# Moving four VectorE jobs between the slots of a hand-ordered audio tower: two statistics and two groups of attention limits

## The chip, the cores and the metric

The kernel runs on one core of a Trainium2 chip. A core has five engines with instruction streams of their own: TensorE (PE, matmuls; PEld is its weight load), VectorE (DVE), ScalarE (ACT), GpSimd (POOL) and SyncE (SP, which here only issues DMAs). They meet through semaphores. SBUF is the working memory, PSUM the memory into which TensorE writes. The metric is the device time of one execution in microseconds (us); lower is better.

## What is computed

The input x is 32 recordings of 80,000 samples. Each becomes 626 frames of 128 coefficients (a windowed MDCT), and on each recording's 626x128 matrix the reference does:

```python
h = mdct(x)                                            # 32 x 626 x 128
xn = layernorm(h)
local = merge(local_attn(heads(xn,Wq1), heads(xn,Wk1), heads(xn,Wv1), 5)) @ Wo1.T + bo1   # keeps the 5 largest scores of a row
glob = merge(softmax_attn(heads(local,Wq2), heads(local,Wk2), heads(local,Wv2))) @ Wo2.T + bo2
r = xn + glob
h = h + (r - mean(r)) / sqrt(var(r) + 1e-5) * gamma + beta
n = layernorm(layernorm(h)) * ln_g + ln_b              # the block normalises its normalised input once more
xa = n @ attn_w.T + attn_b + layernorm(h)
out = h + gelu(mlp_expert(xa) @ next_w.T + next_b)     # 128 -> 512 -> 128, exact gelu
```

Both attentions have 4 heads of 32. For local attention VectorE finds the eight largest scores of each row (MAX8) and from the fifth and sixth a limit; for global attention it finds the maximum. These limits, as rows appended to the transposed operands, are subtracted inside a second matmul that computes the scores transposed, so ScalarE can take the exponential at once.

## The kernel before

The kernel is a software pipeline over recordings. An iteration has two phases, X and Y, of 20 slots each; X0 to X19 and Y0 to Y19 name them here. A slot is one tile of scores: one of five row tiles (four of 128 rows, one of 114) by one of four heads. In X the slots are the first (local) attention of recording j, in Y the second (global) attention of recording j-1. The slot's score matmuls (L572, L573) write one of two PSUM buffers, so the scores of slot k can't start until VectorE has reduced slot k-2: `pe.wait_ge(scores_free, ...)`. VectorE reduces them at L800 (MAX8, writes `top`, X) or at L803 (`tensor_reduce`, writes `most`, Y).

Beside that the slots carry a second stream, the transposed scores of an earlier phase (L586, 25 tiles through three PSUM banks called `ring`), their exponential on ScalarE (L713, writes `prob`), for local attention a mask on VectorE (L850), the products with the values and with ones (L606, L610), a copy to `stage` (ACT L723), and a reciprocal and a product (DVE L864, L869). A third stream is "units", single pieces of the other layers, placed by the table `UNITS`: (name, recording offset, part). The unit `rows2` part 1 transposes the last row tile's limits (PE L640) and copies them to `limit_row` (ACT L412), after which SP sends them to the stack; `wo2` is the output projection, whose copy `xf` GpSimd adds to the residual (L985, writes `hh`); `turn_n` transposes the twice normalised rows `nrm` (PE L635).

Jobs of VectorE that belong to no unit stand in the table `JOBS`, by phase and slot. Within a slot VectorE does, in this order: the reduction of the slot's scores, the jobs, the masks, the reciprocals and products, and the subtractions `lo` (L894) of the units. The jobs are:

- `limits1` (offset, part): ten small instructions (L825 to L843) that turn `top` into limits; part 0 is the first four row tiles, part 1 the fifth.
- `limits2`: two instructions (L841, L843) on `most`.
- `stats_h`, `stats_hh`, `stats_h2`: five `bn_stats` (L881) each, of the MDCT rows, of the residual `hh`, and of its normalised sum `h2` (the trace names it `h`).

GpSimd has one long program an iteration: it adds the bias to the last output rows (L1016), normalises the MDCT rows, adds the finished output (L1021), then computes `hh` (L985), waits for `stats_hh`, takes some twelve steps of mean and inverse deviation (L938 to L956), scales (L961, L989), forms `h2` (L993), waits for `stats_h2`, takes the same steps again and two scalings (L961), the last of which writes `nrm`. So two of VectorE's jobs lie in the middle of GpSimd's chain:

```python
def residual(it, off):
    ...
    pool.tensor_tensor(hh[:], xf[:], hxp_t[:, 1], ALU.add).then_inc(hh_ready, 1)
    norm(it, off, 1, norm_step[1], 0)      # waits for stats_hh
    ...
    pool.tensor_tensor(h2[:], xf[:], hxp_t[:, 0], ALU.add).then_inc(h2_ready, 1)
```

VectorE waits for `hh_ready` and `h2_ready` before the two jobs, and everything behind them on VectorE waits too. At Y0 ScalarE does both exact gelus (`gelus`, L744 and L747) with a table load before and one after.

Of the kernel before, what the change touches and what calls it, by code (L numbers as in the profile page):

```python
# [65 lines left out]
class Plan:  # L66
# [12 lines left out]
        X: {  # L79
            0: [("mdct", 1, 0)],  # L80
            1: [("mdct", 1, 1)],
            2: [("rows2", -2, 1)],
            4: [("turn_n", -3, 0)],
            5: [("turn_n", -3, 1)],
            6: [("mix", -3, 0)],
# [44 lines left out]

    JOBS = {
        X: {
            3: [("stats_h", 1, 0)],
            15: [("limits1", 0, 0)],
            19: [("limits1", 0, 1)],
        },
        Y: {
            0: [("gelus", -3, 0)],
            11: [("stats_hh", -2, 0)],
            15: [("limits2", -1, 0)],  # L140
            17: [("stats_h2", -2, 0)],
            19: [("limits2", -1, 1)],
        },
    }

# [939 lines left out]
```

## Time and profile before

| | us |
|---|---|
| median of 3 runs | 2966.74 (2966.38 to 2972.26) |
| the profiled execution | 2967.65 |
| its span in the trace | 2965.6 |
| PE busy | 2663.4 (90%) |
| DVE busy | 2158.2 (73%) |
| ACT busy | 1717.4 (58%) |
| POOL busy | 1192.2 (40%) |
| mean granted TensorE clock | 0.934 |

The busy figures say which engine is nearest to its limit, not which wait ends last at a place. For that the timeline of one iteration is read engine by engine: an entry has its start, its length, the engine, the line and what is written from what, and in brackets the idle time before it and who ended it. The trace lists consecutive instructions of one kind as one entry with "xN". TensorE's granted clock has two levels in the trace, 1.00 (2.4 GHz) and 0.50 (1.2 GHz); a stretch of windows shows their mean.

### The profile page before, as it was taken

The page shows a single profiled execution, that of the slowest core. Times are in us where ns is not written, and L with a number is a line of the kernel's source. Part 1 is how long each engine was busy: PE and PEld are TensorE (multiplying, and loading weights), DVE is VectorE, ACT ScalarE, POOL GpSimd, SP SyncE. Part 2 cuts the span into 40 slices and gives each one's busy share as a digit, 9 for nine tenths or more (in the row PEclk, how much of TensorE's full clock was granted, in tenths as well). Part 3 has the DMA queues.
Part 4 walks back from the last instruction along what each step waited for, and adds up shares of the span by engine and source line. Part 5 has one row for each costly group of instructions (what it writes and reads, how often), then busy time and mean ns, then how long its engine had stood idle before and what let it go on. Part 6 is the DMA issues. An engine that isn't in the chain of part 4 may idle for free.

```text
span 2965.6 us, 69575 instructions
## 1 busy us (share of the span) xinstructions
PE 2663.4 (90%) x26322; PEld 1994.2 (67%) x26322; DVE 2158.2 (73%) x3794; ACT 1717.4 (58%) x3390; POOL 1192.2 (40%) x2059
## 2 busy tenths in 40 slices
PE   4788999999999999999999999998999999999875
PEld 3466766677776677677667667676777766776653
DVE  2678777777877777787777788777778777777630
ACT  1344666665566666556666565666556666655543
POOL 3114333344533344553334454333445433443323
PEclk6789999999999999999999999999999999999987
DMA  2222333233233323223332323332332333222120
GB/s 70 66 69 75 80 80 86 75 79 83 75 85 80 83 73 82 79 73 85 88 79 75 82 75 80 84 88 70 83 79 73 85 80 85 73 75 66 41 53 30
DMA packets 123451, 224.03 MB, mean 76 GB/s; under 512 B 31120, under 2 KB 51152, under 8 KB 123088
## 3 DMA queue, kind: packets, MB, share of 16 engines
q1 hardware_dynamic: 123120, 219.58, 28.3%
q8 instruction: 212, 3.47, 0.5%
q14 instruction: 119, 0.97, 0.1%
HBM read 49.22 MB, written 31.23 MB: 27 GB/s over the span
## 4 chain that ended last, share of the span: by engine, by line
PE 63%; DVE 11%; POOL 9%; ACT 7%; issue 7%; SPq 2%; DMA 1%; POOLq 0%; DVEq 0%; ACTq 0%
PE ring L586 12%; PE product L606 9%; PE product L610 8%; PE scores L572 5%; PE ring L673 5%; PE ring L648 5%; PE scores L573 4%; PE ring L677 4%; DVE prob L850 3%; DVE most L803 3%; PE ring L656 2%; PE ring L626 2%; SPq L486 2%; DVE stage L864 2%; POOL xf L961 2%
## 5 line engine op out<-in xcount | busy, mean ns | idle before, releaser
L713 ACT ACTIVATE prob<-ring 128x512 f32<-128x512 f32 (+3 forms) x1600 | 891.1, 591 | 351.4 <-PE ring L586 278.3
L800 DVE MAX8 top<-scores 128x8 f32<-128x626 f32 (+1 forms) x640 | 510.7, 807 | 453.1 <-PE scores L573 452.6
L803 DVE TENSOR_REDUCE most<-scores 128x1 f32<-128x626 f32 (+1 forms) x640 | 499.9, 795 | 110.4 <-PE scores L573 109.0
L850 DVE SCALAR_TENSOR_TENSOR prob<-prob 128x1024 f32<-128x1024 f32 (+3 forms) x480 | 537.0, 1125 | 6.6 <-ACT prob L713 6.5
L606 PE MATMUL product<-prob,val 128*32 128x256 f32 (+1 forms) x7680 | 529.3, 347 | 2.0 <-DVE prob L850 1.8
L610 PE MATMUL product<-prob,ones 128*32 128x256 f32 (+1 forms) x7680 | 518.5, 342 | 0.0
L1021 POOL TENSOR_TENSOR gz<-gz,h_old 128x640 f32<-128x640 f32 x32 | 49.3, 1539 | 863.6 <-ACT gz L747 863.6
L606 PEld LDWEIGHTS product<-prob,val 128*32 128x32 f32 (+1 forms) x7680 | 206.0, 110 | 167.7 <-ACT prob L713 45.5
L610 PEld LDWEIGHTS product<-prob,ones 128*32 128x32 f32 (+1 forms) x7680 | 241.0, 111 | 112.1 <-issue 2.8
L864 DVE RECIPROCAL stage<-stage 128x128 f32<-128x128 f32 (+1 forms) x320 | 278.3, 902 | 36.8 <-ACT stage L723 36.8
L723 ACT COPY stage<-product 128x512 f32<-128x512 f32 (+1 forms) x192 | 96.9, 504 | 274.8 <-PE product L610 274.8
L938 POOL TENSOR_TENSOR part<-stat 128x5 f32<-128x5 f32 x96 | 76.9, 801 | 420.4 <-DVE stat L881 420.0
L586 PE MATMUL ring<-stack1a 104*128 104x256 f32 (+3 forms) x960 | 216.6, 334 | 29.6 <-ACT prob L713 16.2
L586 PE MATMUL ring<-stack1b 104*128 104x256 f32 (+3 forms) x960 | 213.1, 330 | 23.0 <-ACT prob L713 15.1
L894 DVE TENSOR_TENSOR lo<-full,hi 128x242 fp32r<-128x242 f32 (+1 forms) x256 | 145.9, 570 | 108.0 <-ACT full L736 95.8
L586 PEld LDWEIGHTS ring<-stack1a 104*128 104x128 f32 (+1 forms) x960 | 151.3, 204 | 94.8 <-issue 32.6
L586 PEld LDWEIGHTS ring<-stack1b 104*128 104x128 f32 (+1 forms) x960 | 148.9, 201 | 85.5 <-issue 32.0
L586 PE MATMUL ring<-stack2b 104*128 104x256 f32 (+3 forms) x960 | 191.5, 317 | 1.2 <-DMA stack2b<-limit_row 1.2
L586 PE MATMUL ring<-stack2a 104*128 104x256 f32 (+3 forms) x960 | 189.4, 314 | 0.5 <-ACT full L736 0.4
L673 PE MATMUL ring<-xaT,expert 128*128 128x242 f32 (+1 forms) x512 | 184.2, 443 | 1.8 <-ACT prob L713 0.3
L985 POOL TENSOR_TENSOR hh<-xf,hxp 128x640 f32<-128x640 f32 x32 | 51.7, 1615 | 331.3 <-ACT xf L425 331.3
L586 PEld LDWEIGHTS ring<-stack2b 104*128 104x128 f32 (+1 forms) x960 | 138.9, 190 | 49.6 <-issue 35.6
(141 smaller groups left out, 5359.0 us busy)
## 6 DMA issues: line engine op xcount, KB each, us to landing
spill<-hx SPq DMA_DIRECT2D x32, 640.0 KB, 2.9
hxp<-spill SPq DMA_DIRECT2D x32, 640.0 KB, 4.0
stack1a<-hi SPq DMA_DIRECT2D x256, 78.2 KB, 2.1
stack1b<-hi SPq DMA_DIRECT2D x256, 78.2 KB, 2.1
stack2a<-hi SPq DMA_DIRECT2D x256, 78.2 KB, 2.1
stack2b<-hi SPq DMA_DIRECT2D x256, 78.2 KB, 2.1
expert<-experts SPq DMA_DIRECT2D x32, 514.5 KB, 3.5
h_old<-h SPq DMA_DIRECT2D x32, 320.0 KB, 2.7
```

Of the source, the lines that this page charges most:

```text
L572: pe.matmul(scores[0:m, k % 2, S0:S1], q, kk[:, 0:N0], start=True, stop=True)
L586: mm = pe.matmul(ring[0:m, at, x * n_c:(x + 1) * n_c], both[:, 1, h, j * P:j * P + m], both[:, 0, h, lo_c:lo_c + n_c], start=True, stop=True)
L606: pe.matmul(product[h * DK:(h + 1) * DK, 0, 0:n_c], val[a][0:m, j, h * DK:(h + 1) * DK], weights[:, h, :], start=(j == 0), stop=False)
L610: mm = pe.matmul(product[h * DK:(h + 1) * DK, 1, 0:n_c], ones[0:m, :], weights[:, h, :], start=False, stop=(j == NT - 1))
L648: mm = pe.matmul(o[:, 0:n_c], w, src[:, lo_c:lo_c + n_c], start=True, stop=True)
L673: mm = pe.matmul(o[:, 0:n_c], expert[:, k * P:(k + 1) * P], xaT[:, lo_c:lo_c + n_c], start=True, stop=True)
L713: act.activation(prob[0:m, plan.place_in(phase, b, BLOCKS, RING), heads[0]:heads[-1] + 1, 0:n_c], ring[0:m, n % BANKS, 0:len(heads) * n_c] ...
L800: dve.max(top[0:m, k, :], src).then_inc(scores_free, 1)
L803: dve.tensor_reduce(most[0:m, k:k + 1], src, AX.X, ALU.max, negate=True).then_inc(scores_free, 1)
L850: dve.scalar_tensor_tensor(here, here, KEPT, here, ALU.is_ge, ALU.mult).then_inc(masked, 1)
L864: dve.reciprocal(here[:, 1, at:at + size], here[:, 1, at:at + size]).then_inc(inverse_found, 1)
L894: dve.tensor_tensor(lo[:, w, lo_c:lo_c + n_c], full[:, (n - 1) % 2, 0:n_c], hi[:, w, lo_c:lo_c + n_c].bitcast(F32), ALU.subtract).then_inc ...
```

## The change

Two tables are edited. Nothing is added or taken away; all engines do the same instructions on the same data. GpSimd's and SyncE's streams keep their order.

```diff
@@ UNITS, X
-            2: [("rows2", -2, 1)],
+            3: [("rows2", -2, 1)],
@@ JOBS
         X: {
+            1: [("limits2", -2, 1)],
             3: [("stats_h", 1, 0)],
             15: [("limits1", 0, 0)],
-            19: [("limits1", 0, 1)],
         },
         Y: {
             0: [("gelus", -3, 0)],
-            11: [("stats_hh", -2, 0)],
+            4: [("limits1", 0, 1)],
+            9: [("stats_hh", -2, 0)],
             15: [("limits2", -1, 0)],
-            17: [("stats_h2", -2, 0)],
-            19: [("limits2", -1, 1)],
+            16: [("stats_h2", -2, 0)],
         },
```

The first place is the beginning of phase Y on VectorE. Before, from Y1's product (L869) over the reductions of Y2 to Y4 to the reduction of Y5:

```order
L869 TENSOR_TENSOR attnT<-stage 128x256
L803 TENSOR_REDUCE most<-scores 128x1 x3
L864 RECIPROCAL stage<-stage 128x114
L850 SCALAR_TENSOR_TENSOR prob<-prob 128x1024
L803 TENSOR_REDUCE most<-scores 128x1
```

and now:

```order
L803 TENSOR_REDUCE most<-scores 128x1 x3
L825 TENSOR_TENSOR step_of<-top 128x4
L826 TENSOR_SCALAR step_of<-top 128x4
L827 TENSOR_TENSOR step_of<-top 128x4
L828 TENSOR_SCALAR step_of<-top 128x4
L830 SCALAR_TENSOR_TENSOR step_of<-step_of 128x4
L832 SCALAR_TENSOR_TENSOR step_of<-top,step_of 128x4
L834 TENSOR_TENSOR step_of<-step_of 128x4
L836 TENSOR_TENSOR step_of<-step_of 128x4
L841 CAST limit<-step_of 128x4
L843 TENSOR_TENSOR limit<-step_of,limit 128x4
L864 RECIPROCAL stage<-stage 128x114
```

The ten instructions of `limits1` part 1 stood between X19's MAX8 and Y0's reduction; they now stand behind Y4's reduction.

The second place is VectorE from Y9 to Y12. Before:

```order
L803 TENSOR_REDUCE most<-scores 128x1
L850 SCALAR_TENSOR_TENSOR prob<-prob 128x1024
L894 TENSOR_TENSOR lo<-full,hi 128x384
L803 TENSOR_REDUCE most<-scores 128x1
L894 TENSOR_TENSOR lo<-full,hi 128x242
L803 TENSOR_REDUCE most<-scores 128x1
L881 BN_STATS stat<-hh 128x6 x5
L850 SCALAR_TENSOR_TENSOR prob<-prob 114x1024
L803 TENSOR_REDUCE most<-scores 128x1
```

and now:

```order
L803 TENSOR_REDUCE most<-scores 128x1
L881 BN_STATS stat<-hh 128x6 x5
L850 SCALAR_TENSOR_TENSOR prob<-prob 128x1024
L894 TENSOR_TENSOR lo<-full,hi 128x384
L803 TENSOR_REDUCE most<-scores 128x1
L894 TENSOR_TENSOR lo<-full,hi 128x242
L803 TENSOR_REDUCE most<-scores 128x1
L850 SCALAR_TENSOR_TENSOR prob<-prob 114x1024
L803 TENSOR_REDUCE most<-scores 128x1
```

The first row is Y9's reduction and the last Y12's; the statistics of `hh` now stand ahead of the reductions of Y10 and Y11.

The third place is VectorE from Y16 to Y19. Before:

```order
L803 TENSOR_REDUCE most<-scores 114x1
L850 SCALAR_TENSOR_TENSOR prob<-prob 128x1024
L864 RECIPROCAL stage<-stage 128x128 x2
L803 TENSOR_REDUCE most<-scores 114x1
L881 BN_STATS stat<-h 128x6 x5
L850 SCALAR_TENSOR_TENSOR prob<-prob 128x1024
L869 TENSOR_TENSOR attnT<-stage 128x256
L803 TENSOR_REDUCE most<-scores 114x1 x2
```

and now:

```order
L803 TENSOR_REDUCE most<-scores 114x1
L881 BN_STATS stat<-h 128x6 x5
L850 SCALAR_TENSOR_TENSOR prob<-prob 128x1024
L864 RECIPROCAL stage<-stage 128x128 x2
L803 TENSOR_REDUCE most<-scores 114x1
L850 SCALAR_TENSOR_TENSOR prob<-prob 128x1024
L869 TENSOR_TENSOR attnT<-stage 128x256
L803 TENSOR_REDUCE most<-scores 114x1 x2
```

The statistics of `h2` moved ahead of Y16's mask and reciprocals. Behind Y19's reduction, in the last row, the two instructions of `limits2` part 1 are gone; they stand behind X1's reduction, and `rows2` part 1 on TensorE and ScalarE went from X2 to X3.

## Rows read from the trace of the kernel before

**Rows 1.** The page, busy time: engine, us, share of the span, instructions.

```profile
PE 2663.4 (90%) x26322; PEld 1994.2 (67%) x26322; DVE 2158.2 (73%) x3794; ACT 1717.4 (58%) x3390; POOL 1192.2 (40%) x2059
```

**Rows 2.** Waits: engine and line, releaser, us in total, times, longest.

```profile
PE scores L572 <- DVE most L803: 99.1, 98, 2.7
...
PE ring L635 <- POOL nrm L961: 44.3, 20, 17.1
```

**Rows 3.** Timeline of TensorE, one iteration: start, us, instruction, idle before.

```profile
1014.39 0.51 PE L586 MATMUL ring<-stack1b 104*128 104x256 f32 x2 [0.63 <-ACT prob L713]
...
1019.73 0.31 PE L572 MATMUL scores<-stack2a 96*128 96x314 f32 x1
...
1028.54 0.35 PE L572 MATMUL scores<-stack2a 96*128 96x314 f32 x1
...
1029.52 0.41 PE L572 MATMUL scores<-stack2a 96*128 96x314 f32 x1 [0.25 <-DVE most L803]
...
1048.34 0.40 PE L572 MATMUL scores<-stack1a 96*128 96x314 f32 x1 [1.80 <-DVE most L803]
...
1060.00 0.63 PE L635 MATMUL ring<-ident,nrm 128*128 128x128 f32 x4 [0.47 <-POOL nrm L961]
```

**Rows 4.** Timeline of VectorE, the same iteration.

```profile
1008.05 0.17 DVE L825 TENSOR_TENSOR step_of<-top 128x4 f32<-128x4 f32 x1
...
1009.57 0.81 DVE L803 TENSOR_REDUCE most<-scores 128x1 f32<-128x626 f32 x1
...
1014.01 2.26 DVE L803 TENSOR_REDUCE most<-scores 128x1 f32<-128x626 f32 x3
...
1018.03 0.80 DVE L803 TENSOR_REDUCE most<-scores 128x1 f32<-128x626 f32 x1
...
1023.03 2.36 DVE L850 SCALAR_TENSOR_TENSOR prob<-prob 128x1024 f32<-128x1024 f32 x1
...
1029.39 1.05 DVE L881 BATCH_NORM_STATS2 stat<-hh 128x6 f32<-128x128 f32 x5
1030.36 1.20 DVE L850 SCALAR_TENSOR_TENSOR prob<-prob 114x1024 f32<-114x1024 f32 x1
...
1040.76 1.95 DVE L850 SCALAR_TENSOR_TENSOR prob<-prob 128x1024 f32<-128x1024 f32 x1
...
1047.40 1.51 DVE L803 TENSOR_REDUCE most<-scores 114x1 f32<-114x626 f32 x2
...
1057.22 0.82 DVE L800 MAX8 top<-scores 128x8 f32<-128x626 f32 x1 [2.94 <-PE scores L573]
```

**Rows 5.** Timeline of GpSimd, the same iteration.

```profile
1022.76 1.55 POOL L985 TENSOR_TENSOR hh<-xf,hxp 128x640 f32<-128x640 f32 x1 [8.96 <-ACT xf L425]
...
1041.77 2.34 POOL L993 TENSOR_TENSOR h<-xf,hxp 128x640 f32<-128x640 f32 x1
```

**Rows 6.** Timeline of VectorE and TensorE, Y5 and Y7 of an iteration at full clock.

```profile
1717.06 0.80 DVE L803 TENSOR_REDUCE most<-scores 128x1 f32<-128x626 f32 x1
```

```profile
1718.00 0.32 PE L572 MATMUL scores<-stack2a 96*128 96x314 f32 x1
```

**Rows 7.** Timeline of TensorE, X0 and X4 of an iteration at full clock.

```profile
1658.44 0.38 PE L572 MATMUL scores<-stack1b 96*128 96x314 f32 x1 [1.78 <-DVE most L803]
...
1670.70 0.85 PE L635 MATMUL ring<-ident,nrm 128*128 128x128 f32 x4 [2.70 <-POOL nrm L961]
```

**Rows 8.** Stretches from X0 on: bounds, us, PE PEld DVE ACT POOL busy, clock, DMA.

```profile
527.60:532.60 5.00, 5.00 (x32) 4.87 (x34) 4.07 (x8) 0.59 (x1) 3.85 (x7) 0.67 0.09 10
...
1658.40:1663.40 5.00, 4.96 (x57) 4.26 (x60) 4.93 (x9) 0.93 (x2) 3.88 (x6) 1.00 0.20 23
...
2617.30:2622.30 5.00, 4.98 (x23) 5.00 (x24) 3.87 (x7) 0.59 (x1) 3.83 (x7) 0.50 0.10 13
```

**Rows 9.** Stretches of 6 us from 3 us behind Y0, the same columns.

```profile
491.50:497.50 6.00, 4.02 (x22) 2.99 (x22) 6.00 (x8) 5.43 (x11) 1.54 (x1) 1.00 0.33 108
...
2667.80:2673.80 6.00, 4.02 (x17) 3.24 (x17) 5.73 (x8) 5.31 (x10) 1.54 (x1) 0.77 0.33 108
```

## The prediction, made before the changed kernel ran

> **What bounds the kernel now.** I read the page's busy times first: TensorE is at 90%, VectorE at 73% [rows 1]. That makes TensorE the engine whose idle time is to be explained. The waits name two of its releasers that the change touches: VectorE's Y reductions (99.1 us in 98 waits) and GpSimd's `nrm` (44.3 us in 20, of which one alone is 17.1) [rows 2]. The totals don't say where, so I went through one iteration in time order, TensorE beside VectorE. Iterations are 87.07 us apart: X0 of one is at 527.6, X0 of the twenty-fourth after it at 2617.3 [rows 8]. There are 32 of them, one for each recording.
>
> The reader is to see four places. At Y3/Y4 TensorE waits for ScalarE, which is in the gelus (0.63 us) [rows 3]. From Y4 on VectorE has no idle entry until Y13, 1014.01 to 1034; at Y13 TensorE waits 0.25 us for the reduction of Y11, which ends as the statistics behind it start, at about 1029.4, and Y12, right before it, has next to nothing to spare [rows 3, 4]. At X0 TensorE waits 1.80 us for the reduction of Y18, which ends at 1048.2 [rows 3, 4]. At X4 it waits 0.47 us for `nrm` [rows 3]. So phase Y is tied to VectorE at its middle and at its end; phase X is tied to TensorE: VectorE idles 2.94 us at X2 [rows 4].
>
> The clock stands beside that. In the 5 us from X0 on, the granted clock is between 0.50 and 0.70 in 23 of 25 iterations, and 1.00 in two [rows 8]; it falls behind the 1.80 us in which TensorE stood still. The cost: from X0 to the start of the wait for `nrm` it is 1059.53 - 1048.34 = 11.19 us in the iteration shown, and 1668.00 - 1658.44 = 9.56 us at full clock, 1.6 us less [rows 3, 7]. In the 6 us around the stop at Y3/Y4, where TensorE is busy 4.0 us, the clock is below 1 in 18 of 26 [rows 9].
>
> **The change, part by part,** in us for each iteration.
>
> `limits1`, part 1. It takes from 1008.05 to about 1009.4, 1.35 us [rows 4]. Removed from before Y0 it gives nothing in this iteration: Y0's scores end when it ends, and whatever VectorE gains in Y0 to Y3 it loses at Y4, whose scores come after TensorE's wait for ScalarE. Put behind Y4 it lands where VectorE has no idle time. TensorE at Y7 needs Y5's reduction: that ends at 1018.83, TensorE comes at 1019.73, 0.90 to spare [rows 3, 4]; at full clock it comes 0.14 behind it (1717.86, 1718.00) [rows 6]. So TensorE loses 1.35 - 0.90 = 0.45, or 1.2 at full clock, or nothing where the clock is low for longest. What VectorE itself loses is less than 1.35, because of the mask in Y8: it starts at 1023.03, takes 2.36 where the next one in the rows takes 1.20, and ends 1.1 behind GpSimd's addition of `hh`, at 1024.31 [rows 4, 5]. Its end hangs on that addition, and with it on TensorE's `wo2` in Y7 and Y8. So at Y9 VectorE is late by what TensorE lost at Y7. I take +0.6 (0 to 1.3).
>
> Here the Trainium skill bears. The row shows that the mask didn't share with GpSimd's addition but stood until it ended [rows 4, 5]. The page "SBUF — State Buffer" says, under the contention rules, that a VectorE instruction with two SBUF inputs and a GpSimd instruction that reads SBUF exclude each other for the whole instruction, whichever issues first. By this rule, the trace agrees, the limits' time is partly swallowed there; if the two engines shared instead, the term would be 1.35.
>
> `stats_hh` from Y11 to Y9. Five `bn_stats` take 0.97 (1029.39 to 1030.36) [rows 4]. VectorE need not wait: `hh` is ready at 1024.31, and Y9's reduction ends at 1026.1. But the reductions of Y10 and Y11 come 0.97 later, and TensorE at Y12 and Y13 waits for exactly these, with 0.1 or nothing to spare [rows 3, 4]. What stands after them on VectorE comes no later than before, and TensorE's path behind Y13 (the `down` unit and three blocks of products) is its own, so the loss stays. +0.97.
>
> `stats_h2` from Y17 to Y16. It needs `h2`, ready at 1044.11 [rows 5]. The statistics of `hh` now end some 2 to 2.7 earlier, so `h2` comes at about 1041.4 to 1042.1; VectorE ends Y16's reduction at 1040.8 plus the 1.6 lost so far, 1042.4. It fits, by 0.3 to 1. (1040.8 is where its mask starts [rows 4].) The mask in Y16 was slowed by GpSimd too, and the reciprocals can't start before ScalarE's copy; the statistics now fill that hole. That mask took 1.95, 0.75 more than an undisturbed one [rows 4], so 0.75 of the statistics' 0.97 no longer stands before Y18, and X0's wait goes from 1.80 to 1.05. -0.75 (0 to -0.97).
>
> `nrm`. The statistics of `h2` end near 1043.4 instead of 1046.0, and X0 comes 0.8 later, so `nrm` comes about 3.4 earlier against X0, more than the 2.70 that it was late even at full clock [rows 7]; the wait at X4 goes. It was 0.47 in the iteration shown; all of them but the longest make 27.2 us, over 32 iterations 0.85, and some of those are in the filling and draining [rows 2, 3]. -0.6 (-0.4 to -0.85).
>
> `limits2` part 1 and `rows2` part 1. Two small instructions move from the end of Y19 into X1, in front of VectorE's 2.94 us of idle time [rows 4]: nothing. `rows2` in X3 takes one of three ring banks shortly before `turn_n`; 0 to +0.2 for an exponential that must be out first, taken as +0.05. Its SP transfer is used in X16, a dozen slots on. The queue behind it holds the residual's load for Y8 and the second stack, neither near.
>
> The clock. At X0 the stop shrinks from 1.80 to 1.05, and falls in the same place; I take half of the 1.6 as recovered: -0.8 (0 to -1.5). At Y12 and Y13 TensorE now stops for 0.95 and 0.3 beside smaller waits that are there already, and there the clock is full now. The nearest rows are those of Y3/Y4: 2 us of 6 stopped, in two pieces, low clock in 18 of 26 [rows 9]. Seven in ten of 1.6: +1.1 (0 to +1.6), and this part of TensorE's path has no cover.
>
> **Sum:** 0.6 + 0.97 - 0.75 - 0.6 + 0.05 - 0.8 + 1.1 = +0.57 an iteration, over 32 iterations +18 us. Against the profiled execution's 2967.65 that is 2985.6; it ran 0.9 above the median of 2966.74, so 2985.
>
> **The rivals.**
>
> It gets faster. The same stalls, but the clock goes the other way: a stop of 1.05 at X0 no longer lowers it at all (-1.5), and the stop at Y12 lowers it seldom (0 to +0.5). The terms without the clock are +0.27, and 0.27 - 1.5 + 0.25 = -1.0, that is 2936, or with less of both 2958. For it: the two iterations at full clock show what X0 to X4 can be, 9.56, and they gain nothing now only because `nrm` isn't there, 2.70 late [rows 7], which the change mends. Against it: the low clock at Y3/Y4 behind stops that are in sum not much longer.
>
> It cancels. The clock's two terms balance and the mask swallows all of the limits: within 6 us of 2967.
>
> It gets slower by more: `h2` is late. If GpSimd's chain behind the earlier statistics takes as long as before plus the collisions with VectorE's masks, over 14.4 instead of 13.7, VectorE stands at Y16 before mask, reciprocals and Y17's reduction, and what it stands comes back at X0 one for one. The price is 0.3 to 1.0 an iteration and keeps the clock low at X0: 3000 to 3030. It decides when `h2` comes later than 1.6 behind its own Y16.
>
> **How the numbers follow.** The forecast 0.49 (2973 to 3008), faster 0.28 (2935 to 2960), cancels 0.14, late `h2` 0.09. A measurement of this kernel tells about 0.2%, 6 us, from no change. So faster 0.28, same 0.14, slower 0.58. The range 2940 to 3012 leaves out the lowest of the faster case and the upper half of the last. Slower cases alone reach 2973 to 3020.
>
> **What would show it.** In the profile after: TensorE's L572 at Y7 with 0.5 to 1.3 idle before it released by L803; at Y12 about 0.95 and at Y13 about 0.3; at X0 1.05 instead of 1.80; at X4 none for `nrm`; stretches of clock 0.5 behind Y12 and fewer behind X0; `bn_stats` of `h2` with no idle before it. Wrong would be: no wait at Y12 (then VectorE isn't the bound there), a wait of VectorE at Y16, or a wait at X0 unchanged. If the stalls are as said and the time is below 2960, the clock's terms had the wrong size.

## The result, and the profile after

| | before | after |
|---|---|---|
| median | 2966.56 (4 runs) | 2997.31 (2992.14 to 3001.09, 4 runs) |
| profiled execution | 2967.65 | 2999.58 |
| span | 2965.6 | 2996.9 |
| mean granted clock | 0.934 | 0.929 |

The ratio of the times is 1.0104, with a 95% interval of 1.0082 to 1.0125: the kernel is slower, by 31 us or 0.96 us an iteration. The predicted time was 2985, its range 2940 to 3012.

The page of the kernel after, busy times:

```profile
PE 2706.0 (90%) x26322; PEld 2011.1 (67%) x26322; DVE 2084.8 (70%) x3794; ACT 1720.2 (57%) x3390; POOL 1137.2 (38%) x2059
```

Beside [rows 1] this says most of it. TensorE does the same 26322 instructions and is busy for 42.6 us more, while the rest of the span, in which it is idle, shrank from 302.2 to 290.9 us. The change did take stalls away; the instructions got slower. VectorE and GpSimd are busy for 73 and 55 us less, with the same instructions too.

Waits of TensorE in the kernel after (line, releaser, us in total, times, longest):

```profile
PE scores L572 <- DVE most L803: 100.7, 134, 3.1
PE ring L586 <- ACT prob L713: 43.1, 62, 1.3
PE ring L635 <- POOL nrm L961: 22.4, 3, 17.2
```

Against [rows 2] the waits for VectorE are as long in sum, in 134 pieces where there were 98. The waits for `nrm` are down to three, all in the draining at the end. New is 43.1 us for ScalarE's `prob`, 31.2 before.

Timeline of TensorE in the kernel after, the iteration whose Y0 is at 1025.0 (start, us, instruction, idle before):

```profile
1028.80 0.41 PE L572 MATMUL scores<-stack2a 96*128 96x314 f32 x1 [0.68 <-DVE most L803]
...
1031.09 0.51 PE L586 MATMUL ring<-stack1b 104*128 104x256 f32 x2 [1.30 <-ACT prob L713]
...
1038.17 0.31 PE L572 MATMUL scores<-stack2a 96*128 96x314 f32 x1
...
1046.15 0.41 PE L572 MATMUL scores<-stack2a 96*128 96x314 f32 x1 [0.74 <-DVE most L803]
...
1047.19 0.63 PE L572 MATMUL scores<-stack2a 96*128 96x314 f32 x1 [0.23 <-DVE most L803]
...
1066.76 0.38 PE L572 MATMUL scores<-stack1a 96*128 96x314 f32 x1 [1.04 <-DVE most L803]
...
1078.16 0.60 PE L635 MATMUL ring<-ident,nrm 128*128 128x128 f32 x4
```

The rows are Y3, the tile in Y4, Y7, Y12, Y13, X0 and X4; they answer to [rows 3]. Y12 stops for 0.74, X0 for 1.04, X4 not at all. At Y4 TensorE waits for ScalarE for 1.30. Y7 is without a stop in this iteration, where the clock was low ahead of it. In 12 of the 25 steady iterations it has one, of 0.82 to 1.06; in five more it is under 0.1.

Timeline of VectorE, the same iteration:

```profile
1031.92 0.81 DVE L803 TENSOR_REDUCE most<-scores 128x1 f32<-128x626 f32 x1 [1.42 <-PE scores L573]
1032.65 0.15 DVE L825 TENSOR_TENSOR step_of<-top 128x4 f32<-128x4 f32 x1
...
1040.78 1.31 DVE L850 SCALAR_TENSOR_TENSOR prob<-prob 128x1024 f32<-128x1024 f32 x1
...
1042.73 1.05 DVE L881 BATCH_NORM_STATS2 stat<-hh 128x6 f32<-128x128 f32 x5
...
1059.91 1.05 DVE L881 BATCH_NORM_STATS2 stat<-h 128x6 f32<-128x128 f32 x5
```

VectorE gained in Y0 to Y3 what the limits had taken, and gave it back as 1.42 us of idle time ahead of Y4 (1.31 on average). Y8's mask takes 1.31 where [rows 4] have 2.36; on average it is 1.71 and was 2.05. Neither `bn_stats` entry has idle time in front: `h2` comes in time.

Stretches of 5 us of the kernel after, from X0 on, and then from 21.5 us behind Y0, where Y12's stop lies (bounds, us, PE PEld DVE ACT POOL busy with their instructions, clock, DMA):

```profile
537.60:542.60 5.00, 5.00 (x28) 4.89 (x28) 3.68 (x6) 0.59 (x1) 4.63 (x8) 0.66 0.11 13
...
714.30:719.30 5.00, 4.96 (x56) 4.26 (x60) 4.97 (x9) 0.92 (x2) 4.57 (x8) 1.00 0.21 28
...
2653.60:2658.60 5.00, 4.97 (x59) 4.27 (x62) 4.97 (x9) 0.94 (x2) 4.58 (x8) 1.00 0.13 16
```

```profile
517.20:522.20 5.00, 4.75 (x14) 2.89 (x12) 4.34 (x5) 0.60 (x1) 3.85 (x8) 0.66 0.41 97
...
694.60:699.60 5.00, 4.55 (x24) 2.71 (x28) 5.00 (x7) 1.77 (x5) 4.04 (x10) 1.00 0.53 127
```

X0 is at 537.6 first and at 2653.6 twenty-four iterations on: 88.17 us each, 87.07 before. Behind X0 the clock is still below 1 in 20 of 25 (23 in [rows 8]), in 5.00 busy microseconds of which TensorE starts 28 instructions and not 56. Behind Y12 it is below 1 in 21 of 26; the same stretches of the kernel before all stand at 1.00.

For the experiments the same account is made of each kernel, over its 25 steady iterations: the period, the idle time of TensorE (the stops, entries of over 0.06 us), and the time at a granted clock of 0.50, split by where it lies. X means from Y17 through X0 and the rest of phase X. The profiled execution of a kernel may lie 0.3% off its median (the one with the limits back in X19 lies 7.3 us below, that with `stats_hh` alone 6.1 below), so times are compared by medians and places by this table.

| us an iteration | period | stops | low clock | Y2 to Y9 | Y10 to Y16 | X |
|---|---|---|---|---|---|---|
| before | 87.05 | 5.59 | 7.24 | 3.28 | 0 | 3.96 |
| after | 88.12 | 5.27 | 8.74 | 3.28 | 2.73 | 2.73 |
| only `limits1` | 88.27 | 6.18 | 8.46 | 3.82 | 0.68 | 3.96 |
| only `stats_hh` | 90.12 | 6.51 | 12.29 | 4.10 | 2.73 | 5.46 |
| only `stats_h2` | 88.74 | 5.89 | 11.06 | 4.23 | 0 | 6.83 |
| only `limits2`, `rows2` | 86.70 | 5.09 | 6.96 | 2.18 | 0 | 4.78 |
| after, limits back in X19 | 86.55 | 5.11 | 5.19 | 0.96 | 2.46 | 1.77 |
| after, limits in Y3 | 87.51 | 5.01 | 8.19 | 2.73 | 3.00 | 2.46 |
| before, X0 filled | 88.75 | 6.31 | 6.69 | 3.28 | 0 | 3.41 |
| after, X0 filled | 86.33 | 4.12 | 5.46 | 3.41 | 2.05 | 0 |
| after, X0 and Y12 filled | 85.43 | 3.46 | 3.41 | 3.41 | 0 | 0 |
| limits back, both filled | 85.27 | 3.43 | 3.41 | 3.41 | 0 | 0 |

### The profile page after: what moved, and what is told of

Read it like the earlier page. It is cut to its first block, busy times and chain, and to the rows that moved or that the text cites. A ratio compares the mean times of both kernels' runs of the same rounds, so it can differ in the third digit from the quotient of the medians.

```text
span 2996.9 us, 69575 instructions
## 1 busy us (share of the span) xinstructions
PE 2706.0 (90%) x26322; PEld 2011.1 (67%) x26322; DVE 2084.8 (70%) x3794; ACT 1720.2 (57%) x3390; POOL 1137.2 (38%) x2059
## 3 DMA queue, kind: packets, MB, share of 16 engines
q8 instruction: 211, 3.46, 0.5%
## 4 chain that ended last, share of the span: by engine, by line
PE 69%; DVE 15%; ACT 7%; issue 5%; POOL 2%; SPq 1%; DMA 1%; POOLq 0%; DVEq 0%; ACTq 0%
PE ring L586 12%; PE product L606 11%; PE product L610 10%; PE scores L572 6%; PE ring L677 5%; PE ring L673 5%; DVE most L803 5%; PE scores L573 4%; PE ring L648 4%; PE ring L626 4%; DVE prob L850 3%; DVE stage L864 2%; PE ring L656 2%; DVE stat L881 2%; PE ring L660 2%
## 5 line engine op out<-in xcount | busy, mean ns | idle before, releaser
L850 DVE SCALAR_TENSOR_TENSOR prob<-prob 128x1024 f32<-128x1024 f32 (+3 forms) x480 | 508.8, 1066 | 4.9 <-ACT prob L713 4.9
L938 POOL TENSOR_TENSOR part<-stat 128x5 f32<-128x5 f32 x96 | 87.8, 914 | 491.3 <-DVE stat L881 491.3
L586 PE MATMUL ring<-stack1b 104*128 104x256 f32 (+3 forms) x960 | 210.9, 327 | 26.7 <-ACT prob L713 20.6
L677 PE MATMUL ring<-gT,expert 128*128 128x242 f32 (+1 forms) x512 | 177.3, 497 | 3.0 <-ACT gT L744 3.0
```

Source lines behind the costliest of these rows:

```text
L586: mm = pe.matmul(ring[0:m, at, x * n_c:(x + 1) * n_c], both[:, 1, h, j * P:j * P + m], both[:, 0, h, lo_c:lo_c + n_c], start=True, stop=True)
L677: mm = pe.matmul(o[:, 0:n_c], expert[:, HID + k * D:HID + (k + 1) * D], gT[:, k, lo_c:lo_c + n_c], start=(k == 0), stop=(k == KH - 1))
L850: dve.scalar_tensor_tensor(here, here, KEPT, here, ALU.is_ge, ALU.mult).then_inc(masked, 1)
```

## The experiments

### Each part alone

Theory A, from the result: the stops are as predicted and the clock's share was too small. Theory B: the terms themselves are wrong, the limits' or that of the statistics of `hh`. Each part was made alone in the kernel before, and the limits taken back out of the kernel after. In the cuts of `JOBS` below, `X:` and `Y:` stand for the phase of the line. The kernel before took 2969.56 in these runs; its medians in the groups of runs lie between 2966.56 and 2969.96, so a difference between groups is known to some 3 us.

```diff
 only_limits
-X:  19: [("limits1", 0, 1)]
+Y:  4: [("limits1", 0, 1)]
```

> The kernel before with limits1 part 1 alone moved from X19 to Y4. Theory A (VectorE's order): in the profile of after TensorE stops 0.43 us an iteration at Y7 for Y5's reduction; that alone should come here, and GpSimd's addition of hh takes up the rest, so +0.4 to +0.7 us an iteration, 2980 to 2990 us, with X0's stop unchanged at 1.80 and no stop at Y12 over 0.1. Theory B (the clock alone makes the loss): after has 0.3 us less of stops an iteration than before and still takes 1.1 more; a new stop at Y7 lowers the clock in dense products, so over +1.0 an iteration, above 2998 us. Theory C (nothing is due to the limits): within 6 us of 2966.6.

3000.39, ratio 1.0102 (1.0086 to 1.0119): as slow as all four together, and in Theory B's range. But the stop at Y7 is hardly there in the profile (7 of 25 iterations, 0.09 an iteration), so neither theory has its mechanism. The stop for ScalarE at Y4 is 1.27 where it was 0.83, and the low clock behind it comes in all 26 stretches of 10 us that begin 3 us behind Y0, 18 before. From Y0 to Y8 that makes 13.37 where the kernel before has 13.00. A good third of the loss lies elsewhere: the wait for `nrm` at X4 is 1.07 an iteration and was 0.59, and with the low clock behind it the way from there to X8 takes 9.21 where it took 8.81. Y12 to Y14 takes another 0.34 more, with low clock in 6 of 26 stretches where there was none.

```profile
PE ring L635 <- POOL nrm L961: 56.4, 19, 17.2
```


```diff
 only_hh
-Y:  11: [("stats_hh", -2, 0)]
+Y:  9: [("stats_hh", -2, 0)]
```

> The kernel before with stats_hh alone moved from Y11 to Y9. Theory A: the reductions of Y10 and Y11 come 0.97 us later and TensorE stops for them at Y12 and Y13; X0's stop stays 1.80 and the wait for nrm at X4 stays, since stats_h2 stands where it stood. +0.97 and +1.0 to +1.3 for the low clock behind the stop at Y12: 3025 to 3045 us, slower than the full change. Theory B (stops without the clock): +0.97 an iteration, 2998 us. Theory C: hh ready earlier pays back at X4: 2970 to 2985 us.

3064.71, ratio 1.0332 (1.0294 to 1.0370), by far the worst, and above Theory A's range. Timeline of TensorE in it, X0 and X4 of one iteration, and of VectorE in Y16 and Y17 just before:

```profile
1084.68 0.38 PE L572 MATMUL scores<-stack1a 96*128 96x314 f32 x1 [1.07 <-DVE most L803]
...
1096.96 1.09 PE L635 MATMUL ring<-ident,nrm 128*128 128x128 f32 x4 [2.73 <-POOL nrm L961]
```

```profile
1077.83 1.22 DVE L850 SCALAR_TENSOR_TENSOR prob<-prob 128x1024 f32<-128x1024 f32 x1
...
1081.30 1.05 DVE L881 BATCH_NORM_STATS2 stat<-h 128x6 f32<-128x128 f32 x5
```

Two things follow. Y16's mask takes 1.22 here, 1.95 in [rows 4], and X0's stop is down to 1.07 although `stats_h2` was not moved. GpSimd's addition of `h2` comes earlier because the statistics of `hh` do, and no longer meets that mask: X0's gain is the work of the `hh` move. And since the statistics of `h2` still wait in Y17 for their turn, `nrm` comes about as long behind X0 as before, 11.80 us and 11.55; TensorE, which does more of its work at full clock there, waits 1.68 an iteration for it, 0.59 before. Behind that wait the clock is low for 3.57 us an iteration, 0.27 before, and the way from X4 to X8 takes 10.23 where it took 8.81: this is the part that no theory had.

```diff
 only_h2
-Y:  17: [("stats_h2", -2, 0)]
+Y:  16: [("stats_h2", -2, 0)]
```

> The kernel before with stats_h2 alone moved from Y17 to Y16. Theory A: h2 is ready at 1044.1 in the iteration read and Y16's reduction ends at 1040.8, so VectorE stands about 3.3 us at Y16, and X0's stop grows from 1.80 to about 4.5; the wait at X4 goes. +2.1 to +2.7 an iteration, 3035 to 3055 us. This is the price of the rival in which h2 is late. Theory B (VectorE's reciprocals wait for ScalarE's copy anyway and cover most of it): +0.5 to +1.5, 2983 to 3015 us.

3013.71, ratio 1.0149 (1.0134 to 1.0164), at the top of Theory B's range. Timeline of VectorE from Y16 on, then of TensorE at Y19:

```profile
1064.47 1.07 DVE L881 BATCH_NORM_STATS2 stat<-h 128x6 f32<-128x128 f32 x5 [2.53 <-POOL h L993]
1065.45 1.21 DVE L850 SCALAR_TENSOR_TENSOR prob<-prob 128x1024 f32<-128x1024 f32 x1
1066.58 1.76 DVE L864 RECIPROCAL stage<-stage 128x128 f32<-128x128 f32 x2
1068.25 0.75 DVE L803 TENSOR_REDUCE most<-scores 114x1 f32<-114x626 f32 x1
```

```profile
1069.06 0.49 PE L572 MATMUL scores<-stack2a 96*114 96x314 f32 x1 [2.43 <-DVE most L803]
```

This is the rival of the late `h2`, made real: VectorE stands for 2.53 us with mask, reciprocals and Y17's reduction behind it, and TensorE stops for 2.43 at Y19. It doesn't occur in the kernel after, since the `hh` move brings `h2` forward. In exchange the wait for `nrm` is gone from the steady iterations.

```diff
 limits_back: the change without
-X:  19: [("limits1", 0, 1)]
+Y:  4: [("limits1", 0, 1)]
```

> The changed kernel with limits1 part 1 put back from Y4 to X19, the other three moves kept. Theory A: TensorE's stop at Y7 (0.43 us an iteration) goes, the stop at Y12 grows from 0.61 to about 0.9 because TensorE is there earlier, X0's stop stays 1.05: -0.4 to -0.7 us an iteration against after, 2975 to 2985 us. Theory B (the stretch up to Y12 is TensorE's own and the limits are hidden): within 6 us of after's 2997. Theory C (the limits make the whole loss): below 2966 us.

2960.62, ratio 0.9968 (0.9957 to 0.9979), as in Theory C. Three of the four moves together are a small gain, the limits' move costs 36.7 us on top of them, 1.15 an iteration, and without it the change would not be slower. Its stops differ from those of the kernel after by 0.16 only; the low clock between Y2 and Y9 by 2.32, and in phase X by 0.96.

The four parts alone come to +31, +95 and +44, and (below) -9, and together to +31. They are anything but additive: `stats_hh` needs `stats_h2` behind it, and the other way round.

### How much of the limits' price is Y7, and how much Y3

In `limits_y3` the limits stand one slot earlier than in the kernel after, in VectorE's idle time ahead of Y4's reduction. The kernel before took 2969.96 in this group.

```diff
 limits_y3: the change, but
-Y:  4: [("limits1", 0, 1)]
+Y:  3: [("limits1", 0, 1)]
```

> The changed kernel with limits1 part 1 at Y3 instead of Y4. In the profile of after VectorE ends Y3's reduction at 5.50 us behind Y0 and starts Y4's at 6.91, with nothing between; the ten instructions take 1.3 to 1.4. Theory A: they fit, the stop at Y7 goes, Y5's reduction starts at 9.7 again, the stop at Y12 grows to 0.75: -0.6 to -1.5 us an iteration against after, 2950 to 2980 us. Theory B (it is the removal from X19 that costs: Y3's scores come 0.45 sooner and ScalarE's stop behind them grows from 0.83 to 1.25, with low clock from Y4 on in every iteration): 2975 to 2997 us.

2979.94, ratio 1.0037 (1.0024 to 1.0050), where the ranges of the two theories overlap. The stop at Y7 is gone (0.04), and 17 us with it: 0.54 of the 1.15. The other 0.60 remain, and with them what every version with the limits out of X19 has. The two stops of Y3 and Y4, 1.08 for VectorE and 0.85 for ScalarE in `limits_back`, are 0.68 and 1.22 here, as long in sum. Stretches of 10 us from 3 us behind Y0, first `limits_back`, then `limits_y3`:

```profile
661.50:671.50 10.00, 8.01 (x39) 6.23 (x39) 9.94 (x13) 8.49 (x17) 1.54 (x1) 0.83 0.20 65
748.50:758.50 10.00, 7.85 (x48) 5.92 (x51) 10.00 (x14) 9.16 (x19) 1.54 (x1) 1.00 0.20 66
```

```profile
494.80:504.80 10.00, 7.96 (x41) 6.61 (x41) 9.73 (x24) 8.59 (x18) 1.54 (x1) 0.83 0.20 65
...
845.80:855.80 10.00, 8.02 (x34) 6.82 (x34) 9.18 (x23) 8.25 (x17) 1.54 (x1) 0.66 0.20 65
```

The clock is below 1 in 8 of 26 such stretches with the limits in X19, in 18 with them in Y3, in 24 with them in Y4. That the undivided stop for ScalarE is the cause fits, but the kernel before, with 1.07 and 0.83, has 18 too. So what the clock did earlier in the iteration may count as well, and the mechanism inside this zone stays open.

### Filling the stops

If the clock is what costs, matmuls that nobody needs should pay for themselves. Fillers of 256 columns go into the next free `ring` bank ahead of a slot's scores; nothing reads what they write, and every bank is written anew by its next user.

```diff
+            FILL = {(0, 0): (3, 256)}
+            issued = [0]
+
+            def fill(phase, k):
+
+                for _ in range(FILL.get((phase, k), (0, 0))[0]):
+                    place_free(pe, issued[0])
+                    pe.matmul(ring[:, issued[0] % BANKS, 0:FILL[phase, k][1]], ident[:], columns(FILL[phase, k][1]),
+                              start=True, stop=True)
...
             def score(it, phase, k):
                 off = plan.S_OFF[phase]
+                fill(phase, k)
```

Phase and slot are (0, 0) for X0 and (1, 12) for Y12; `issued` counts the uses of the ring. Three at X0 in the kernel before:

> The kernel before, with three matmuls of 256 columns, whose result nobody reads, put on TensorE ahead of X0's scores, in the 1.80 us in which it stands; they write the ring bank that comes next. No other engine does anything else. Theory A: the stop lowers the clock, so with the stop filled the clock stays at 1.00 from X0 on and X4 is reached 1.6 us sooner; but nrm isn't there, TensorE stands 2.2 to 2.7 us at X4, and the clock falls there, in dense products: +0.5 to +2.5 us an iteration, 2983 to 3050 us. That would show why the change needed the earlier statistics of h2 to get anything out of X0. Theory B (the clock recovered is kept): -1.0 to -1.6, 2918 to 2935 us. Theory C (the stop has nothing to do with the clock): unchanged clock from X0 on, 2967 us.

3021.81, ratio 1.0178 (1.0163 to 1.0193): slower, with this wait of TensorE and this stretch from X0 on:

```profile
PE ring L653 <- POOL nrm L979: 109.2, 32, 17.1
```

```profile
1070.80:1075.80 5.00, 4.96 (x57) 4.27 (x60) 4.93 (x9) 0.93 (x2) 3.89 (x6) 1.00 0.20 34
```

(L653 and L979 are L635 and L961, moved by the added lines.) The clock behind X0 is 1.00 in every iteration, and none of it is kept: from X0 to the transposition in X4 it takes 12.27 where it took 11.78. The wait for `nrm` rose from 44.3 [rows 2] to 109.2 us, and the low clock came behind it, from X4 on, in all 25. In the kernel before the low clock behind X0 was free, because `nrm` was later still.

Two at X0 and one at Y12 in the kernel after (2 for X0, 1 for Y12):

> The changed kernel with two such matmuls ahead of X0's scores (a stop of 1.05 us) and one ahead of Y12's (0.61 us). Theory A (what the change costs is TensorE's clock behind the stops at X0 and Y12, each low in 20 of 25 iterations): both stretches go to 1.00, -1.5 to -2.6 us an iteration against after, 2915 to 2950 us, faster than the kernel before, though no wait is any shorter. Theory B (the cost is the waits themselves): within 6 us of 2997. Theory C (the matmuls only get in the way): above 3003.

2921.50, ratio 0.9838 (0.9822 to 0.9854): 75.8 us below the kernel after, though 96 matmuls were added. The fillers don't bring their slots forward: from Y8 to Y12 it takes 7.98 (8.05 without them), from Y14 to X0 11.95 with them and without. What is shorter lies behind them: Y12 to Y14 takes 7.17 and not 8.23, X0 to the transposition in X4 9.77 and not 11.07. The stretches at X0 and at Y12 in it:

```profile
529.80:534.80 5.00, 5.00 (x60) 4.27 (x64) 4.97 (x9) 0.99 (x2) 4.64 (x8) 1.00 0.22 28
```

```profile
510.70:515.70 5.00, 4.77 (x34) 2.87 (x38) 4.63 (x6) 1.18 (x2) 3.85 (x8) 1.00 0.51 123
```

Then two at X0 alone, in the kernel after:

> The kernel after with two filler matmuls ahead of X0's scores and none at Y12; nobody reads what the fillers write. With fillers at both places it took 2921.5, 75.8 less than the kernel after. Theory that each stop lowers its own stretch: 20 low stretches in 25 iterations lie at X0 and 20 at Y11 to Y12, so about half of the 76 comes back here: 2950 to 2968, with Y12's stretches still low in some 20 of 25. Rival, the stretches hang together (one goes, another comes, as in the kernel before with fillers): 2980 to 3000, with more low stretches elsewhere, at X4 or Y3.

2952.06, ratio 0.9940 (0.9926 to 0.9955; this group's kernel before took 2968.51). So the fillers at X0 bring 45.3 us, 1.41 an iteration, and the one at Y12 another 30.5, 0.95 an iteration. In the profile most of the first part, 1.29, lies from X0 to X4. The low clock at Y12 fell a little by itself (from 21 of 26 stretches to 15), the one in Y2 to Y9 did not.

The same fillers with the limits back in X19:

> The three moves without the limits (2960.6 us) with the same fillings as in the run above: two matmuls at X0 (stop 1.05), one at Y12 (stop 0.74). In limits_back the clock is low from X0 on in 13 of 25 iterations and behind Y12 in 17. Theory A: both go, -1.0 to -2.0 us an iteration, 2897 to 2930 us. Theory B (the waits, not the clock): 2960 us.

2917.19, ratio 0.9823 (0.9804 to 0.9841), the fastest version that was run, 1.8% below the kernel before. With the fillers in place the limits' move costs 4 us instead of 37: all low clock that is left lies between Y2 and Y9, as much in the one as in the other. The intervals of this version and of `fill_both` overlap.

### The two small moves, and TensorE's order at Y4

```diff
 only_d
@@ UNITS, X
-2: [("rows2", -2, 1)]
+3: [("rows2", -2, 1)]
@@ JOBS
+X:  1: [("limits2", -2, 1)]
-Y:  19: [("limits2", -1, 1)]
```

> The kernel before with only limits2 part 1 moved to X1 and rows2 part 1 to X3. Theory: VectorE's two small instructions lie ahead of an idle stretch; the one cost is the stop of 0.11 us an iteration that TensorE has for ScalarE in X3 in the kernel after and not before, 3.5 us in 32 iterations. So 0 to +4 us, the same within the measurement. Rival: the stop falls into the stretch of low clock behind X0 and keeps the clock low for longer: +10 to +20 us.

2959.14, ratio 0.9968 (0.9956 to 0.9981): 9 us faster, which neither side expected. GpSimd in the kernel before (first fence, from one iteration) and in this one, the step L952 behind the statistics of `h2` and its neighbour:

```profile
1048.87 0.19 POOL L950 TENSOR_SCALAR ve<-var 128x5 f32<-128x5 f32 x1 [0.20 <-POOL var L948]
1049.24 2.25 POOL L952 TENSOR_TENSOR rstd<-ve,half_neg 128x5 f32<-128x5 f32 x1 [0.18 <-POOL ve L950]
```

```profile
1048.70 1.22 POOL L950 TENSOR_SCALAR ve<-var 128x5 f32<-128x5 f32 x1 [0.20 <-POOL var L948]
1050.11 1.18 POOL L952 TENSOR_TENSOR rstd<-ve,half_neg 128x5 f32<-128x5 f32 x1 [0.18 <-POOL ve L950]
```

All of L952 in the kernel before, then in this one (us in total, mean ns):

```profile
L952 POOL TENSOR_TENSOR rstd<-ve,half_neg 128x5 f32<-128x5 f32 x96 | 144.5, 1506 | 17.9 <-POOL ve L950 17.9
```

```profile
L952 POOL TENSOR_TENSOR rstd<-ve,half_neg 128x5 f32<-128x5 f32 x96 | 113.5, 1182 | 17.9 <-POOL ve L950 17.9
```

Without the two instructions at the end of Y19, VectorE's next masks start earlier; the first, in this kernel:

```profile
1048.66 1.21 DVE L850 SCALAR_TENSOR_TENSOR prob<-prob 114x1024 f32<-114x1024 f32 x1
```

GpSimd's short steps fall differently against the masks, and `nrm` is ready 10.87 us behind X0 instead of 11.55. TensorE never waits for it in a steady iteration. But this isn't where the 9 us are: from X0 to the transposition in X4 it takes 11.86, 11.78 before, since the clock there is low for 4.41 us of it, 3.45 before. What is shorter in the profile is the way from Y3 to Y8, by 0.27 of 0.35, with low clock in 10 of 26 stretches and not 18. Why there, isn't shown.

On GpSimd's steps the Trainium skill bears again, "SBUF — State Buffer", section "Who interferes with whom": of a VectorE instruction with two SBUF inputs and a GpSimd instruction that reads SBUF, the later one blocks until the earlier is done. The trace agrees: L950 works on five columns and takes 0.19 alone; here it starts 0.04 behind the mask, takes 1.22 and ends at 1049.92, while the mask ends at 1049.87.

In the kernel after, TensorE does Y4's scores ahead of the tile that waits for ScalarE:

```diff
                 for slot in range(TILES):
+                    first = (phase, slot) in {(1, 4)}
+                    if first and plan.s_tile(it, phase, slot):
+                        score(it, phase, slot)
                     for back, q, s in plan.t_phase(it, phase, slot):
...
-                    if plan.s_tile(it, phase, slot):
+                    if not first and plan.s_tile(it, phase, slot):
                         score(it, phase, slot)
```

> The kernel after, but TensorE does Y4's scores ahead of the transposed tile that waits for ScalarE behind the gelus. The stop there should shrink from 1.23 to about 0.78 and VectorE's 1.42 us of idle time ahead of Y4's reduction should go. Theory that the limits cost by making VectorE late at Y7 and Y12 and by the clock behind this stop: -0.45 at Y4, -0.43 at Y7, part of the 0.61 at Y12, and fewer low stretches at Y5 to Y7 (21 of 25 now): 2930 to 2955. Rival, the later stops come back whatever VectorE gains (GpSimd's and ScalarE's chains set them): only the 0.45, 2980 to 2990.

2974.08, ratio 1.0020 (1.0011 to 1.0029). The stops fell by 0.61, Y7's nearly to nothing; Y12's went from 0.61 to 0.74, as VectorE catches up and TensorE comes earlier. 23 us, between the two ranges expected.

The same order on top of the fastest version:

> The three useful moves of the change (statistics of hh in Y9, of h2 in Y16, limits2 and rows2 a phase on), limits1 part 1 left in X19, fillers at X0 (two) and Y12 (one), which took 2917.2, and now Y4's scores ahead of the tile that waits for ScalarE. Theory: 0.45 less stop there, 14 us, and fewer low stretches at Y3 and Y4 (20 in 25 iterations): 2880 to 2905. Rival, TensorE only comes earlier to its next wait for VectorE: 2910 to 2920.

2937.80, ratio 0.9893 (0.9878 to 0.9908): 20.6 us slower than without it, above both ranges. With the limits in X19 Y2's reduction ends later, and TensorE at Y4 waits for it, ahead of a tile that ScalarE would have released sooner:

```profile
1097.89 0.63 PE L586 MATMUL scores<-stack2b 96*128 96x314 f32 x1 [1.33 <-DVE most L824]
```

A stop of 0.85 became one of 1.33. What helps with one order of VectorE harms with the other.

## Why the prediction was right or wrong

- **The sign and the range** held; the sum was 0.4 an iteration too low. It can be laid against TensorE's path, from the start of one slot to that of another, means over the 25 steady iterations of the profiled executions (whose difference is 1.07, the medians' 0.96), in us an iteration:

| from, to | terms of the prediction | predicted | before | after | difference |
|---|---|---|---|---|---|
| Y0, Y8 | `limits1` | 0.6 | 13.00 | 13.55 | 0.55 |
| Y8, Y14 | `stats_hh` 0.97, clock behind Y12 1.1 | 2.07 | 14.17 | 16.28 | 2.11 |
| Y14, X0 | X0's stop | -0.75 | 12.68 | 11.95 | -0.73 |
| X0, transposition in X4 | wait for `nrm` -0.6, clock -0.8, `rows2` 0.05 | -1.35 | 11.78 | 11.07 | -0.71 |
| X4, Y0 | none | 0 | 35.42 | 35.27 | -0.15 |

  The shortfall is in one row: from X0 to X4 the prediction took 1.35 off, and the change took 0.71 off.

- **The limits.** The size came out, in part by luck, for not all of the mechanism did. "Removed from before Y0 it gives nothing" was right for the order of events: VectorE idles 1.42 us ahead of Y4 for what it won. But TensorE's two stops at Y3 and Y4 were redistributed, 0.40 less for VectorE and 0.40 more for ScalarE. The stop at Y7, priced at 0.45 to 1.2, is 0.41 on average. On top of the other three moves the limits cost 1.15 (`limits_back`), of which 0.60 stays when the stop at Y7 is gone (`limits_y3`); TensorE's stops are no longer there than in `limits_back`, 5.01 and 5.11, so that this part is low clock. The prediction priced the clock at X0 and at Y12 and nowhere between. It couldn't see either that the other three moves would by themselves shorten Y0 to Y8, from 13.00 to 12.47 in the profile of `limits_back`; the limits' move takes that back. Why the clock is lower there in the one than in the other stays open: with the fillers in place it is 3.41 us of low clock with the limits in either slot.
- **The clock behind X0** is the step that failed. I booked half of 1.6 as recovered, on top of the whole wait for `nrm`, -1.4 together. The wait went, 0.59. Up to the start of that wait it was 11.16 from X0, and is 11.07: 0.1 came back from the clock, or 0.2 without the 0.11 that `rows2` costs in X3. From X0 to the transposition in X4 it took 11.78 on average and takes 11.07, 0.7 less. In the kernel before, the low clock there hid under the late `nrm`, as `before_fill_x0` shows: at full clock TensorE came early and waited. Behind the stop of 1.05 the clock is still low in 20 of 25 iterations, and now nothing hides it: from X0 to X4 it is 11.40 in the iteration shown above, and 9.78 in one at full clock (timeline of TensorE in the kernel after, X0 and X4):

```profile
714.35 0.38 PE L572 MATMUL scores<-stack1a 96*128 96x314 f32 x1 [1.05 <-DVE most L803]
...
724.13 0.60 PE L635 MATMUL ring<-ident,nrm 128*128 128x128 f32 x4
```

  The fillers at X0 gave 1.41.

- **The clock behind Y12**, 1.1 in the prediction, is 0.95 by its filler. The price was taken from the stops at Y3 and Y4, another place, so that it fits is partly luck.

- **X0's stop** came out at 1.05 as predicted, for another reason. The prediction let the moved statistics of `h2` fill the hole of a slowed mask. `only_hh` has 1.07 with them unmoved: the mask is no longer slowed. What `stats_h2` brings is the early `nrm`, 7.1 us behind X0 and not 11.6, which was predicted, in the size too.
- **The statistics of `hh`** delay Y12 as foreseen. The idle entries at Y12 say less than the 0.97, 0.61 on average in the kernel after and 0.74 in `limits_back`, but the entries of matmuls are drawn longer than the distance to the next one, and cover part of the stop. Timeline of TensorE at Y12, in the kernel before and in `limits_back`:

```profile
1028.20 0.50 PE L586 MATMUL ring<-stack1b 104*128 104x256 f32 x2 [0.27 <-ACT prob L713]
1028.54 0.35 PE L572 MATMUL scores<-stack2a 96*128 96x314 f32 x1
```

```profile
1024.28 0.50 PE L586 MATMUL ring<-stack1b 104*128 104x256 f32 x2 [0.27 <-ACT prob L713]
1025.53 0.41 PE L572 MATMUL scores<-stack2a 96*128 96x314 f32 x1 [0.75 <-DVE most L803]
```

  Y12's scores follow the matmuls ahead of them by 0.34 in the first and by 1.25 in the second, 0.91 later. On average Y8 to Y12 takes 7.07 before, 7.98 in `limits_back` and 8.05 after. At Y13, where 0.3 was foreseen, the stop is 0.15; it was 0.24 before.
- **The rivals.** Faster by clock: it assumed that a stop of 1.05 at X0 no longer lowers the clock, and that one at Y12 seldom does; 20 of 25 and 21 of 26 say otherwise. Late `h2`: didn't occur, and `only_h2` shows what it would have cost. Cancelling: excluded by the interval.

## What to carry to other kernels

Where the profile shows the same instructions busy for longer and the idle time smaller, look at the granted clock before looking for a wait. Here a stop of 0.7 to 1 us cost its own length and then, in four of five iterations, instructions behind it at half the clock, and three dummy matmuls an iteration in two such places were worth 2.5% in the kernel after. First find out what the recovered clock runs into: three such matmuls in one place cost 1.8% where the next wait was for another engine's chain. Measure what a move costs from slot to slot along the path, and not by the idle entries alone. And try moves that belong together as one, and each alone only to understand them: here a single one of a pair cost three times what the whole change did.

## What the runs showed of the hardware

- GpSimd's steps on five columns that take 0.19 us alone take 1.0 to 1.2 when a VectorE mask with two SBUF inputs is under way; L952, 1.17 alone, then takes 2.24. Moving two instructions of 0.17 us on VectorE changed the mean of L952 from 1506 to 1182 ns.
- `nrm` comes later when TensorE is faster: 12.13 us behind X0 with the clock at 1.00 (`before_fill_x0`), 11.55 on average before, with GpSimd's program unchanged and begun 2.15 us ahead of X0 in both. Other steps are slowed: L998 takes 0.68 on average where it took 0.23, one of the `xf` steps (L961) 0.88 where it took 0.48.
- Behind idle time of 1.05 us at X0, with TensorE otherwise busy, the clock was low in 20 of 25 iterations; with 0.13 us of it left, and fillers in the rest, in none of 25.
